# Cross-attention with low-rank adapters: adapters sent once, k/v weights and context in alternation, value steps inside the first keys

## The chip, the cores and the metric

The kernel runs on the 8 NeuronCores of one Trainium2 chip. Each core computes two of the 16 batch elements, on its own; no core waits for another. A core has TensorE (matmuls; PE in the profile), VectorE (DVE), ScalarE (ACT), GpSimd (POOL) and SyncE (SP, which here only issues DMAs), and 16 DMA engines. The metric is the device time of the slowest core in microseconds.

## The reference

Queries come from `x` (16 x 112 x 1024), keys and values from `ctx` (16 x 375 x 1024). Every projection is a linear layer with a low-rank adapter of rank 16. There are 32 query heads and 8 key/value heads of width 32.

```python
def lora_linear(x, W, A, B): return x @ W + 2.0 * (x @ A @ B)
q = lora_linear(x, Wq, Aq, Bq)               # 112 x 1024, 32 heads
k = lora_linear(ctx, Wk, Ak, Bk)             # 375 x 256, 8 heads, each serves 4 query heads
v = lora_linear(ctx, Wv, Av, Bv)             # 375 x 256
attn = softmax(q @ k.T / sqrt(32)) @ v
out = x + lora_linear(attn, Wo, Ao, Bo)
```

## The kernel before

**Split numbers.** Most matmuls take each fp32 operand as a high part (rounded, type fp32r) and a low part (the rest). ScalarE writes the high part, VectorE or GpSimd subtracts it from the raw value for the low part, and `mm3` (L486 to L488) makes three matmuls of it: high x high, high x low, low x high.

**Query projection.** `Wq` comes in 16 pieces `n` (8 chunks `k` of the 1024 input rows, two halves of columns), the first of them in two DMAs, so 17 loads of 128 partitions (L365); `x` comes in 8 chunks (L364). For each piece TensorE makes 12 matmuls of 224 columns (2 batch elements x 112 rows) into banks 0 to 3 of PSUM. ScalarE and VectorE split a piece (L732, L869), GpSimd the chunks of x (L445).

**Adapters.** For k and v the adapter is folded into the weights: `fold(k)` (L497) multiplies `akv_stack` by `bkv_stack` into a bank, and VectorE adds it to the raw weight chunk (`wkv_add`, L840). Then ScalarE (`kv_hi`, L753) and VectorE (`kv_lo`, L845) split the sum. For q the path is x A (`x_a`, L510 and L511, 16 matmuls), a turn through ScalarE and VectorE (L772, L901), and 8 matmuls with B (L542) onto the query banks. To get the three products in one matmul, the adapters lie stacked: copies of A and B side by side or one below the other, some as high parts, some as low parts. Before, the host sends all copies: `bkv` 96 x 512, `akv_t` 96 x 1024, `aq` 128 x 8 x 96, `bq` 96 x 1024 floats (192, 384, 384 and 384 KB), and `ao`, `bo` like `aq`, `bq` for the output. `ab_hi` (L723 to L725), `a_lo` (L858), `b_lo` (L863, for q on GpSimd, L448) fill the stacks.

**Order of loads (SP, one queue).** x and Wq in turn; `bkv` and `akv_t` after piece 9 (`KVAB_AFTER`), `aq` and `bq` after piece 11 (`QAB_AFTER`), then all 8 chunks of the k/v weights (256 KB each, L373), then 8 chunks of context for batch 0 (L376, 188 KB each), then 8 for batch 1.

**Order on TensorE.** Pieces 0 to 15, with folds after the pieces named in `FOLD_AFTER` and `x_a` after piece 14; the correction with B; eight keys steps of batch 0 (`keys(0, k)`, six matmuls of 376 columns each). Everything behind that follows `ORDER`, one list for all engines, made by spreading the steps of each kind evenly over hand-set `WINDOWS`. At its head stand the keys of batch 1 (`keys(1, k)`), the values (`values(p, i)`: three pairs `p` of token tiles, 16 steps each, three matmuls of 256 columns a step), and the raw scores for the maximum (`natural(u, p)`, L582: unit `u` is a half of the heads for one batch element; two matmuls into one of two scratch pairs of banks, then a VectorE reduction of 0.94 us over 750 columns, L925). `turn_max(u)` transposes a unit's maxima, ScalarE negates them (L800), and a DMA (L409) puts them as row 97 into the stacked queries. Only then the unit's scores run (`score`, L620), 12 a unit, with exp on ScalarE (L817), sums on GpSimd (L472, L478), weighted values and denominators (L633, L652), the reciprocal (L932), and the output projection (`o_step`, again L486 to L488).

**Stacks of q and k.** The scores are one matmul over 96 or 97 rows: three copies of a head's 32 rows (high, high or low). SP makes them with 12 DMAs for the queries (`stack_queries`, L385) and 12 for the keys of each batch (`stack_keys`, L394), waiting for the subtractions ahead of them, in its one queue; the DMA of the maxima of unit 0 stands behind the 12 of batch 1.

In `ORDER`, between the first raw scores of unit 0 and the first score, stand the last keys step, 15 more raw-score pairs and 30 value steps (all 16 of pair 0 and 14 of pair 1).

## Time and profile before

| what | value |
|---|---|
| median of 3 runs | 157.55 us (157.48 to 158.06) |
| profiled execution, slowest core (6) | span 156.8 us |
| all cores in it | 152.0 to 156.8 us |
| TensorE busy | 139.2 us (89% of the span) |
| TensorE weight loads | 110.3 us (70%) |
| VectorE, ScalarE, GpSimd busy | 94.3, 72.3, 73.3 us |
| DMA | 23.75 MB, mean 151 GB/s |

The span is the time from the first to the last instruction of a core; the profiled execution has no time of its own beside it, so its span stands against the median of the runs. Busy times overlap, so they don't add up to the span; what sets the end is read from the stretches and the chain of waits. "Idle before" in a row is the time for which the engine stood still just before that instruction, and the arrow names what released it. The granted clock is 1.00 for 2.4 GHz and 0.50 for 1.2 GHz. A count such as x4 behind one duration means that several instructions in a row are shown as one.

### The profile page before, as it was taken

How to read it: one execution, taken by the hardware profiler on the slowest of the kernel's cores; microseconds unless marked ns; L12 is line 12 of the kernel's file. 1: busy time of each engine (PE TensorE's matmuls, PEld its weight loads, DVE VectorE, ACT ScalarE, POOL GpSimd, SP SyncE). 2: the span in 40 equal slices, each digit the busy share in tenths (PEclk: the TensorE clock that was granted, in tenths of full speed). 3: DMA queues.
4: the chain of work that ended last, by engine and by line, in shares of the span. 5: the costliest groups of instructions: out<-in, count | busy, mean ns of one | idle time of the engine just before them, and what ended most of it. 6: DMA issues, size and time to landing. Idle time of an engine off the chain costs nothing.

```text
span 156.8 us, 2957 instructions; the slowest of 8 cores (152.0 to 156.8 us)
## 1 busy us (share of the span) xinstructions
PE 139.2 (89%) x868; PEld 110.3 (70%) x868; DVE 94.3 (60%) x114; ACT 72.3 (46%) x136; POOL 73.3 (47%) x61
## 2 busy tenths in 40 slices
PE   5989995769998998899989999986995999999991
PEld 4879984759896998998879973433663556637870
DVE  0256437697998207687847778855799248357011
ACT  1557375725996202015056652889495445601000
POOL 3023211440889999100004990799999915600000
PEclk9999999995999999999999999999998579999999
DMA  6799999999959987699506006967300000110011
GB/s 99 167 273 338 274 263 353 282 280 296 298 134 203 223 197 185 131 181 263 119 2 201 4 2 215 263 161 257 150 0 0 0 4 0 59 59 4 0 55 62
DMA packets 13742, 23.75 MB, mean 151 GB/s; under 512 B 1792, under 2 KB 8704, under 8 KB 13728
## 3 DMA queue, kind: packets, MB, share of 16 engines
q1 hardware_dynamic: 13728, 23.57, 56.1%
q8 instruction: 8, 0.13, 0.3%
q14 instruction: 6, 0.05, 0.1%
HBM read 17.56 MB, written 0.92 MB: 118 GB/s over the span
## 4 chain that ended last, share of the span: by engine, by line
PE 40%; SPq 26%; DMA 10%; DVE 9%; issue 8%; ACT 2%; POOL 2%; DVEq 0%; ACTq 0%; POOLq 0%
SPq L394 10%; DMA x_raw<-x_t 7%; SPq L385 6%; PE ps L620 6%; PE ps L486 5%; PE ps L488 5%; PE ps L487 5%; SPq L365 5%; PE ps L633 5%; PE ps L582 4%; PE ps L652 3%; DMA q_stack<-neg_max 3%; SPq L364 2%; POOL prob_sum L478 2%; DVE wq_lo L869 2%
## 5 line engine op out<-in xcount | busy, mean ns | idle before, releaser
L925 DVE TENSOR_REDUCE maxima<-ps 112x2 f32<-112x750 f32 x32 | 29.5, 935 | 15.3 <-PE ps L582 14.3
L817 ACT ACTIVATE probs<-ps 125x448 f32<-125x448 f32 x48 | 25.4, 543 | 22.0 <-PE ps L620 21.8
L472 POOL TENSOR_TENSOR prob_sum<-probs 125x448 f32<-125x448 f32 x16 | 20.2, 1293 | 31.3 <-ACT probs L817 31.3
L486 PE MATMUL ps<-x_hi,wq_hi 128*128 128x224 f32 x64 | 18.6, 291 | 3.8 <-DVE wq_lo L869 3.7
L454 POOL TENSOR_TENSOR ctx_lo<-ctx_raw,ctx_hi 128x376 fp32r<-128x376 f32 (+1 forms) x16 | 17.7, 1143 | 7.2 <-ACT ctx_hi L742 7.2
L869 DVE TENSOR_TENSOR wq_lo<-wq_raw,wq_hi 128x512 fp32r<-128x512 f32 (+1 forms) x17 | 13.4, 807 | 11.8 <-ACT wq_hi L732 11.5
L620 PE MATMUL ps<-q_stack,k_stack 97*125 97x448 f32 x48 | 19.0, 407 | 1.1 <-DMA q_stack<-neg_max 0.9
L487 PE MATMUL ps<-x_lo,wq_hi 128*128 128x224 f32 x64 | 17.9, 280 | 0.0
L488 PE MATMUL ps<-x_hi,wq_lo 128*128 128x224 f32 x64 | 17.9, 280 | 0.0
L582 PE MATMUL ps<-k_stack,q_stack 96*112 96x376 f32 x64 | 16.8, 343 | 1.3 <-DMA k_stack<-k_stage_lo 0.8
L932 DVE RECIPROCAL inverse<-ps 128x112 f32<-128x112 f32 x16 | 12.1, 814 | 7.7 <-PE ps L652 7.7
L486 PEld LDWEIGHTS ps<-x_hi,wq_hi 128*128 128x128 f32 x64 | 12.9, 201 | 5.4 <-issue 5.2
L445 POOL TENSOR_TENSOR x_lo<-x_raw,x_hi 128x224 fp32r<-128x224 f32 x7 | 5.5, 779 | 22.5 <-ACT x_hi L759 22.5
L620 PEld LDWEIGHTS ps<-q_stack,k_stack 97*125 97x125 f32 x48 | 9.2, 193 | 8.6 <-issue 7.6
L486 PE MATMUL ps<-wkv_hi,ctx_hi 128*125 128x256 f32 x48 | 13.7, 286 | 0.0
L487 PE MATMUL ps<-wkv_lo,ctx_hi 128*125 128x256 f32 x48 | 13.4, 280 | 0.0
L488 PE MATMUL ps<-wkv_hi,ctx_lo 128*125 128x256 f32 x48 | 13.4, 280 | 0.0
L486 PE MATMUL ps<-wo_hi,attn_hi 128*112 128x512 f32 x32 | 13.2, 414 | 0.0
L488 PE MATMUL ps<-wo_hi,attn_lo 128*112 128x512 f32 x32 | 12.8, 401 | 0.0
L487 PE MATMUL ps<-wo_lo,attn_hi 128*112 128x512 f32 x32 | 12.8, 399 | 0.0
L487 PEld LDWEIGHTS ps<-x_lo,wq_hi 128*128 128x128 f32 x64 | 12.7, 199 | 0.0
L488 PEld LDWEIGHTS ps<-x_hi,wq_lo 128*128 128x128 f32 x64 | 12.7, 199 | 0.0
(82 smaller groups left out, 289.7 us busy)
## 6 DMA issues: line engine op xcount, KB each, us to landing
wo_raw<-wo SPq DMA_DIRECT2D x8, 512.0 KB, 6.5
wq_raw<-wq SPq DMA_DIRECT2D x15, 256.0 KB, 7.5
wkv_raw<-wkv SPq DMA_DIRECT2D x8, 256.0 KB, 10.1
q_stack<-q_stage_hi SPq DMA_DIRECT2D x8, 224.0 KB, 3.9
...
```

Source lines behind the costliest of these rows:

```text
L394: sp.dma_start(kst[n * HD:(n + 1) * HD, j:NKV:JH, c0:c1].bitcast(F32), src[j * HD:(j + 1) * HD, :, c0:c1].bitcast(F32)).then_inc(k_in[b][j ...
L454: pool.tensor_tensor(ct_lo[:, k, c0:c1], ct_raw[:, k, c0:c1], ct_hi[:, k, c0:c1], ALU.subtract).then_inc(ct_lo_set, 1)
L472: pool.tensor_tensor(prob_sum[:, j, :], probs[:, first % SLOTS, j, :], probs[:, (first + 1) % SLOTS, j, :], ALU.add).then_inc(sum_half, 1)
L486: pe.matmul(dst, l_hi, r_hi, start=start, stop=False, skip_group_check=shared)
L487: pe.matmul(dst, l_hi, r_lo, start=False, stop=False, skip_group_check=shared)
L488: return pe.matmul(dst, l_lo, r_hi, start=False, stop=stop, skip_group_check=shared)
L582: mm = pe.matmul(ps[0:NQ, NAT_BANKS[n % 2][e], 0:NTE], qst[0:STK, h * JH + j, r, b, :], kst[0:STK, h * JH + j, cols], start=True, stop=True)
L620: pe.matmul(ps[0:TR, S_BANKS[s % 2], 0:QH], kst[0:STM, g, t0:t0 + TR], qst[0:STM, g, :, b, :], start=True, stop=True).then_inc(st_done, 1)
L817: act.activation(probs[:, n % SLOTS, j, :], ps[0:TR, S_BANKS[(NS * u + i) % 2], 0:QH], ACT.Exp, scale=SM).then_inc(exp_done, 1)
L869: dve.tensor_tensor(wq_lo[n][:, c0:c1], wq_raw[n][:, c0:c1], wq_hi[n][:, c0:c1], ALU.subtract).then_inc(wq_lo_set, 1)
L925: dve.tensor_reduce(maxima[:, u % 2, 2 * i:2 * i + 2], ps[0:NQ, bank:bank + 2, off:off + NT], AX.X, ALU.max).then_inc(max_done, 1)
L932: dve.reciprocal(inv[:, cols], ps[:, DEN_BANK, cols]).then_inc(inv_set, 1)
```

## The change

- **Adapters sent once.** `bkv` has 32 rows, `akv_t` 32, `bq` and `bo` 32, and `aq` and `ao` 48 columns a chunk instead of 96 (64, 128, 128 and 192 KB). ScalarE writes the high copies of the stack from the one that came: two copies each for `bkv`, `akv`, `b`; one for `a_stack` by a broadcast source. The low parts are subtracted from the raw rows and the first high copy.
- **Places in the queue.** `bkv` and `akv_t` come after piece 11, `aq` and `bq` after piece 15. K/v weight chunks and context chunks of batch 0 alternate. The two DMAs of piece 0 are issued by ScalarE, not SP.
- **Table load.** ScalarE copies four zeros of a small tile first, which has its table loaded before x is there.
- **Folds.** Two folds lie in the query projection (after pieces 14 and 15); each of the other six goes ahead of a keys step of batch 0, as `fold(k + 2)` ahead of `keys(0, k)`, into banks 5 and 7 in turn. `x_a` comes after piece 15.
- **Values of pair 0** leave `ORDER`: two steps go behind each keys step from k = 5 on, the other ten behind the last; they use bank 3. The windows of the pairs 1 and 2 change, so that `ORDER` now has 17 value steps between the first raw scores and the first score (16 of pair 1, one of pair 2).
- **ScalarE and VectorE** follow with their own order: context and k/v weights in turn, the four query copies and subtractions behind step 3.

```diff
@@ -63,16 +63,18 @@
-XA_BANK = 7
-FOLD_BANKS = (4, 5, 6, 4, 5, 6, 4, 5)
-V_BANKS = (6, 4, 5)
+XA_BANK = 4
+FOLD_BANKS = (5, 7, 5, 7, 5, 7, 5, 7)
+V_BANKS = (3, 4, 5)
...
-KVAB_AFTER = 9
-QAB_AFTER = 11
-FOLD_AFTER = (11, 12, 13, 14, 14, 15, 15, 15)
-XA_AFTER = 14
+ACT_LOADS = 2
+KVAB_AFTER = 11
+QAB_AFTER = 15
+FOLD_AFTER = (14, 15)
+Q_AFTER = 3
+V_EARLY = 5
@@ -84,7 +86,7 @@
-    "v": [(19.24, 26.92), (27.32, 36.82), (36.44, 48.84)],
+    "v": [(19.24, 33.82), (34.44, 48.84)],
@@ -126,8 +128,8 @@
-    v = [("v", p, i) for p in range(VP) for i in range(2 * KC)]
-    sequence([v[2 * KC * p:2 * KC * (p + 1)] for p in range(VP)], WINDOWS["v"])
+    v = [("v", p, i) for p in range(1, VP) for i in range(2 * KC)]
+    sequence([v[2 * KC * p:2 * KC * (p + 1)] for p in range(VP - 1)], WINDOWS["v"])
@@ -161,14 +163,14 @@
-    akv_t = dram_in("akv_t", [STK, H])
-    bkv = dram_in("bkv", [STK, 2 * KVW])
+    akv_t = dram_in("akv_t", [HD, H])
+    bkv = dram_in("bkv", [HD, 2 * KVW])
...
-    aq = dram_in("aq", [P, KC, LST])
-    bq = dram_in("bq", [LST, H])
+    aq = dram_in("aq", [P, KC, 3 * R])
+    bq = dram_in("bq", [HD, H])
...
-    ao = dram_in("ao", [P, KC, LST])
-    bo = dram_in("bo", [LST, H])
+    ao = dram_in("ao", [P, KC, 3 * R])
+    bo = dram_in("bo", [HD, H])
@@ -362,17 +366,18 @@
-        sp.dma_start(wq_raw[n][:, c0:c1], wq[h, k, :, c0:c1]).then_inc(wq_in[i], 16)
+        if i >= ACT_LOADS:
+            sp.dma_start(wq_raw[n][:, c0:c1], wq[h, k, :, c0:c1]).then_inc(wq_in[i], 16)
...
-    for k in range(KC):
-        sp.dma_start(wkv_raw[:, :, k, :], wkv[k]).then_inc(wkv_in[k], 16)
...
         for k in range(KC):
+            if b == 0:
+                sp.dma_start(wkv_raw[:, :, k, :], wkv[k]).then_inc(wkv_in[k], 16)
@@ -445,8 +451,7 @@
-    pool.tensor_tensor(b_st[2 * HD:3 * HD, :], b_raw[2 * HD:3 * HD, :], b_st[2 * HD:3 * HD, :], ALU.subtract
-                       ).then_inc(qab_lo, 1)
+    pool.tensor_tensor(b_st[2 * HD:3 * HD, :], b_raw[:, :], b_st[0:HD, :], ALU.subtract).then_inc(qab_lo, 1)
@@ -504,7 +510,7 @@
-        pe.wait_ge(qab_hi, 3)
+        pe.wait_ge(qab_hi, 4)
@@ -530,11 +536,10 @@
-        for f in range(KC):
+        for f in range(len(FOLD_AFTER)):
...
-        if n == XA_AFTER:
-            x_a()
+    x_a()
@@ -546,10 +551,8 @@
     def keys(b, k):
-        if k == 0:
...
-            pe.wait_ge(wkv_sum, max(f for f in range(KC)
-                                    if FOLD_BANKS[f] in K_BANKS[HALVES * b:HALVES * (b + 1)]) + 1)
+        if k == 0 and b:
+            pe.wait_ge(wkv_sum, KC)
@@ -571,6 +571,8 @@
+            if V_BANKS[0] in NAT_BANKS[n]:
+                pe.wait_ge(v_set, 1)
@@ -592,10 +594,12 @@
-        if i == 0:
+        if i == 0 and p == 0:
+            pe.wait_ge(q_lo_set, V_BANKS[0] - Q_BANK + 1)
+        elif i == 0:
...
-        if t // TC:
-            pe.wait_ge(ct_lo_set, KC + k + 1)
+        pe.wait_ge(wkv_lo_set, k + 1)
+        pe.wait_ge(ct_lo_set, KC * (t // TC) + k + 1)
@@ -690,6 +694,17 @@
+    for k in range(KC):
+        if k + len(FOLD_AFTER) < KC:
+            fold(k + len(FOLD_AFTER))
+        keys(0, k)
+        if k >= V_EARLY:
+            values(0, 2 * (k - V_EARLY))
+            values(0, 2 * (k - V_EARLY) + 1)
+    for k in range(KC - V_EARLY, KC):
+        values(0, 2 * k)
+        values(0, 2 * k + 1)
@@ -720,10 +735,13 @@
-        act.activation(a_st[:, :, :], a_raw[:, :, :], ACT.Copy, scale=LORA).then_inc(done, 1)
-        act.activation(b_st[:, :], b_raw[:, :], ACT.Copy).then_inc(done, 1)
-        act.activation(a_even[:, :, :].rearrange("p k (s e r) -> p (k s) e r", e=2, r=R)[:, :, 0, :],
-                       a_raw[:, :, :].rearrange("p k (s e r) -> p (k s) e r", e=2, r=R)[:, :, 0, :],
+        raw = a_raw[:, :, :].rearrange("p k (s r) -> p (k s) r", r=R)
+        act.activation(a_st[:, :, :].rearrange("p k (s e r) -> p (k s) e r", e=2, r=R),
+                       raw.unsqueeze(2).to_broadcast([P, 3 * KC, 2, R]), ACT.Copy, scale=LORA
+                       ).then_inc(done, 1)
+        act.activation(b_st[0:HD, :], b_raw[:, :], ACT.Copy).then_inc(done, 1)
+        act.activation(b_st[HD:2 * HD, :], b_raw[:, :], ACT.Copy).then_inc(done, 1)
+        act.activation(a_even[:, :, :].rearrange("p k (s e r) -> p (k s) e r", e=2, r=R)[:, :, 0, :], raw,
@@ -748,10 +766,19 @@
+    def v_out(p):
+        act.wait_ge(v_done, p + 1)
+        act.activation(v_sb[:, 2 * p:2 * p + 2, :].rearrange("p t n -> p (t n)"),
+                       ps[0:TR, V_BANKS[p], 0:2 * KVW], ACT.Copy).then_inc(v_set, 1)
...
+    for i, (n, c0, c1) in enumerate(WQ_PIECES[:ACT_LOADS]):
+        act.dma_start(wq_raw[n][:, c0:c1], wq[n % HALVES, n // HALVES, :, c0:c1]).then_inc(wq_in[i], 16)
+    act.wait_ge(tiny_set, 1)
+    act.activation(tiny[:, 4:8], tiny[:, 0:4], ACT.Copy).then_inc(tiny_set, 1)
@@ -760,29 +787,30 @@
         wq_split(i)
         if n == KVAB_AFTER + 1:
             act.wait_ge(kvab_in, 32)
-            act.activation(bkv_st[:, :], bkv_raw[:, :], ACT.Copy).then_inc(kvab_hi, 1)
-            act.activation(akv_st[:, :], akv_raw[:, :], ACT.Copy, scale=LORA).then_inc(kvab_hi, 1)
-        if n == QAB_AFTER + 1:
-            act.wait_ge(a_zeroed, 1)
-            act.wait_ge(warmed, 1)
-            ab_hi(qab_in, qab_hi)
-    for k in range(4):
+            act.activation(bkv_st[0:HD, :], bkv_raw[:, :], ACT.Copy).then_inc(kvab_hi, 1)
+            act.activation(akv_st[0:HD, :], akv_raw[:, :], ACT.Copy, scale=LORA).then_inc(kvab_hi, 1)
+            act.activation(bkv_st[HD:2 * HD, :], bkv_raw[:, :], ACT.Copy).then_inc(kvab_hi, 1)
+            act.activation(akv_st[2 * HD:STK, :], akv_raw[:, :], ACT.Copy, scale=LORA).then_inc(kvab_hi, 1)
+    act.wait_ge(a_zeroed, 1)
+    act.wait_ge(warmed, 1)
+    ab_hi(qab_in, qab_hi)
+    for k in range(2):
+        ctx_hi(0, k)
         kv_hi(k)
     act.wait_ge(xa_done, 1)
     act.activation(tq_st[:, :], ps[0:LST, XA_BANK, 0:ROWS], ACT.Copy).then_inc(xa_hi, 1)
-    for k in range(4):
+    for k in range(2, KC):
         ctx_hi(0, k)
-    for k in range(4, 7):
         kv_hi(k)
-    for i in range(2 * HALVES):
-        q_hi(i)
-    ctx_hi(0, 4)
-    kv_hi(7)
-    for k in range(5, KC):
-        ctx_hi(0, k)
-    for k in range(KC):
+        if k == Q_AFTER:
+            for i in range(2 * HALVES):
+                q_hi(i)
+    for k in range(2):
         ctx_hi(1, k)
     keys_hi(0)
+    for k in range(2, KC):
+        ctx_hi(1, k)
+    v_out(0)
     for kind, u, i in ORDER:
         if kind == "o_ab_hi":
@@ -883,30 +908,27 @@
         wq_split(i)
         if n == KVAB_AFTER + 1:
             dve.wait_ge(kvab_hi, 2)
-            dve.tensor_tensor(bkv_st[STACK_END, :], bkv_raw[STACK_END, :], bkv_st[STACK_END, :], ALU.subtract
+            dve.tensor_tensor(bkv_st[STACK_END, :], bkv_raw[:, :], bkv_st[0:HD, :], ALU.subtract
                               ).then_inc(kvab_lo, 1)
-            dve.scalar_tensor_tensor(out=akv_st[STACK_LO, :], in0=akv_raw[STACK_LO, :], scalar=LORA,
-                                     in1=akv_st[STACK_LO, :], op0=ALU.mult, op1=ALU.subtract
+            dve.scalar_tensor_tensor(out=akv_st[STACK_LO, :], in0=akv_raw[:, :], scalar=LORA,
+                                     in1=akv_st[0:HD, :], op0=ALU.mult, op1=ALU.subtract
                                      ).then_inc(kvab_lo, 1)
-        if n == QAB_AFTER + 1:
-            a_lo(qab_hi, qab_lo)
+    a_lo(qab_hi, qab_lo)
     wkv_add(0)
     wkv_add(1)
     kv_lo(0)
-    wkv_add(2)
-    wkv_add(3)
-    kv_lo(1)
-    kv_lo(2)
     dve.wait_ge(xa_hi, 1)
     dve.tensor_tensor(tq_st[STACK_LO, :], ps[STACK_LO, XA_BANK, 0:ROWS], tq_st[STACK_LO, :], ALU.subtract
                       ).then_inc(xa_lo, 1)
-    for k in range(4, KC):
+    wkv_add(2)
+    kv_lo(1)
+    for k in range(3, KC):
         wkv_add(k)
-    kv_lo(3)
-    for i in range(2 * HALVES):
-        q_lo(i)
-    for k in range(4, KC):
-        kv_lo(k)
+        kv_lo(k - 1)
+        if k == Q_AFTER + 1:
+            for i in range(2 * HALVES):
+                q_lo(i)
+    kv_lo(KC - 1)
     keys_lo(0)
     for kind, u, i in ORDER:
@@ -982,7 +1004,7 @@
-return np.ascontiguousarray(np.concatenate([a] * 6, axis=2))
+return np.ascontiguousarray(np.concatenate([a] * 3, axis=2))
```

## Rows read from the trace of the kernel before

**Rows 1.** spans and mean granted TensorE clock of the cores

```profile
core 6: 156.8 us, clock 0.967
```

**Rows 2.** busy time of each engine in stretches; then granted clock, DMA share, GB/s

```profile
14.00:20.00 6.00, 6.00 (x55) 6.00 (x55) 2.99 (x5) 2.68 (x5) 1.71 (x2) 1.00 1.02 291
...
36.00:38.00 2.00, 2.00 (x12) 2.00 (x12) 2.00 (x4) 1.23 (x2) 0.00 (x0) 0.50 1.02 300
...
42.00:52.00 10.00, 9.44 (x50) 8.36 (x51) 8.56 (x10) 8.04 (x19) 9.33 (x8) 1.00 0.80 186
...
80.00:100.00 20.00, 19.71 (x141) 14.88 (x139) 15.38 (x18) 11.23 (x23) 10.35 (x8) 1.00 0.35 103
```

**Rows 3.** timeline of TensorE: start, us, operation, count, idle before and its releaser

```profile
25.78 0.34 PE L486 MATMUL ps<-x_hi,wq_hi 128*128 128x224 f32 x1 [1.86 <-DVE wq_lo L869]
...
34.53 1.25 PE L497 MATMUL ps<-bkv_stack,akv_stack 96*128 96x512 f32 x2 [1.33 <-DVE wkv_raw L840]
35.58 0.39 PE L510 MATMUL ps<-x_hi,a_stack 128*96 128x224 f32 x1
...
38.57 0.34 PE L486 MATMUL ps<-x_hi,wq_hi 128*128 128x224 f32 x1
...
40.88 1.05 PE L542 MATMUL ps<-xa_stack,b_stack 96*128 96x224 f32 x8
42.12 0.41 PE L486 MATMUL ps<-ctx_hi,wkv_hi 128*128 128x376 f32 x1 [0.19 <-issue]
...
51.81 0.33 PE L486 MATMUL ps<-ctx_hi,wkv_hi 128*128 128x374 f32 x1
...
59.00 0.51 PE L582 MATMUL ps<-k_stack,q_stack 96*112 96x376 f32 x2
```

**Rows 4.** timeline of VectorE (maxima), and the chain of waits: start, us, what

```profile
63.81 7.28 DVE L925 TENSOR_REDUCE maxima<-ps 112x2 f32<-112x750 f32 x7 [1.16 <-PE ps L582]
...
58.85 1.09 SPq L394
...
66.14 0.60 SPq L394
...
74.14 4.63 DMA q_stack<-neg_max
```

**Rows 5.** timeline of all engines at the head

```profile
3.22 1.28 ACT L759 ACT_TABLE_LOAD   x1 [3.22 <-DMA x_raw<-x_t]
...
4.52 0.39 ACT L759 ACTIVATE x_hi<-x_raw 128x224 fp32r<-128x224 f32 x1
...
10.77 0.34 PE L486 MATMUL ps<-x_hi,wq_hi 128*128 128x224 f32 x1 [0.26 <-DVE wq_lo L869]
```

**Rows 6.** the weight loads' line alone: issue ns, first and last start, landing

```profile
L365 SPq DMA_DIRECT2D wq_raw<-wq x17: 417/444/738, 1.5 to 16.9; - x17
...
DMA to landing us min/median/max: 2.5/7.4/11.4
```

**Rows 7.** timelines of VectorE and GpSimd around the first keys

```profile
33.71 1.27 DVE L840 TENSOR_TENSOR wkv_raw<-ps,wkv_raw 128x512 f32<-128x512 f32 x2
...
43.16 2.21 DVE L875 TENSOR_TENSOR q_stage_lo<-ps,q_stage_hi 128x448 fp32r<-128x448 f32 x4
45.28 5.28 DVE L845 TENSOR_TENSOR wkv_lo<-wkv_raw,wkv_hi 128x512 fp32r<-128x512 f32 x4
...
30.64 2.60 POOL L448 TENSOR_TENSOR b_stack<-b_raw,b_stack 32x1024 fp32r<-32x1024 f32 x1 [0.20 <-POOL x_lo L445]
...
44.77 13.33 POOL L454 TENSOR_TENSOR ctx_lo<-ctx_raw,ctx_hi 128x376 fp32r<-128x376 f32 x12 [0.67 <-ACT ctx_hi L742]
```

**Rows 8.** timeline of ScalarE around the output adapter

```profile
105.55 1.04 ACT L724 ACTIVATE b_stack<-b_raw 96x1024 fp32r<-96x1024 f32 x1
...
110.99 0.55 ACT L817 ACTIVATE probs<-ps 125x448 f32<-125x448 f32 x1 [1.12 <-PE ps L620]
```

More of the change, by code:

```diff
@@ L561, in keys @@
                         mm.then_inc(k_done, 1)
-            for k in range(KC):
-                keys(0, k)
             def natural(u, p):
@@ L856, in a_lo @@
                 dve.wait_ge(ready, 1)
[L857 to L859 removed]
+                odd = a_st[:, :, :].rearrange("p k (s e r) -> p (k s) e r", e=2, r=R)[:, :, 1, :]
+                dve.scalar_tensor_tensor(out=odd, in0=a_raw[:, :, :].rearrange("p k (s r) -> p (k s) r", r=R), scalar=LORA,
+                                         in1=odd, op0=ALU.mult, op1=ALU.subtract).then_inc(done, 1)
             def b_lo(ready, done):
                 dve.wait_ge(ready, 2)
[L863 to L864 removed]
+                dve.tensor_tensor(b_st[STACK_END, :], b_raw[:, :], b_st[0:HD, :], ALU.subtract).then_inc(done, 1)
             def wq_split(i):
```

34 lines of the change are left out of this document (15 added, 19 removed).

## The prediction, made before the changed kernel was run

> **What bounds the kernel now.** I read the cores first: the slowest, core 6, sets the time, and all other numbers are its own [rows 1]. Its span is 156.8 us, the median of the runs 157.55 us, so 0.75 us lie outside the span; the sum below is made against 156.8 and the 0.75 is added back. Next the table of stretches [rows 2]. From 14 to 20 us TensorE has no idle time (55 matmuls in 6.00 us, so 0.109 us for one of 224 columns) while the DMA engines are full at 291 GB/s; from 42 to 52 TensorE, VectorE and ScalarE are busy 9.4, 8.6 and 8.0 of 10 us; from 80 to 100 TensorE works 19.71 of 20 us. The reader is to see three regimes: loads first, VectorE beside TensorE in the middle, TensorE alone after that. The PE timeline then gives the marks of the path [rows 3]: x A at 35.58, the last weight piece at 38.57, the correction with B at 40.88, keys of the first batch 42.12, keys of the second 51.81, first raw scores for the maximum 59.00. The chain of waits ends this part with the transposed maxima landing and the first score matmul, 79.12 [rows 4].
>
> **Step 1, the head.** ScalarE loads its table for 1.28 us only after x has landed, and its first copy starts at 4.52 [rows 5]. With the load done early that copy can start at about 3.3. But TensorE works without gaps only from 10.77, where it still waited for weights [rows 5], and these come sooner only by the issues that SP is spared (two, of 0.42 us at least [rows 6]). I take 0.5 us, between 0 (DMA engines as slow to start as now) and 1.2 (the whole table load). The Trainium skill (ScalarE: Activation LUTs, What ACT_TABLE_LOAD costs) adds a drain of about 1.38 us to the load; the copy in rows 5 follows the load with no such gap, and even by that page the load would end near the landing of x, so the step would be worth somewhat less.
>
> **Step 2, adapters once.** Ahead of the last query weight lie now 192+384+384+384 KB of adapters, afterwards 64+128 KB: 1,152 KB less. The last piece is issued at 16.9 and lands up to 11.4 us later, at 28.3 [rows 6]; at 285 KB/us (the 291 GB/s of rows 2) 1,152 KB are 4.0 us, so it lands near 24.3. TensorE then no longer waits for it: pieces 2 to 15 are 14 x 12 x 0.109 = 18.3 us after 10.77. I add 0.3 for small waits, 0.2 for the one fold between them, and 0.6 because ScalarE now makes four adapter copies instead of two between pieces 12 and 13 (1.04 us for 1,024 columns [rows 8], half of that for 512: 3.1 instead of 1.6 us), and take off the 0.5 of step 1: the last piece ends at 29.7, the second fold at 29.9. The waits of 1.86 and 1.33 us in rows 3 are gone.
>
> x A is behind all pieces now. It waits for GpSimd's low part of B, 2.60 us [rows 7], which starts when ScalarE, last of all, has copied A and B after the weights, by my estimate near 28.0 (weights at 26.2, then 0.8 and 1.0): x A starts at 30.7. It takes 16 x 0.11 = 1.8 us at 2.4 GHz; rows 3 show 3.0 us because the clock stood at 1.2 GHz then [rows 2]. Its turn through ScalarE and VectorE (two operations of 224 columns at 0.39 [rows 5] and the hand-overs, an estimate of 1.1 us) was hidden under the last piece and three folds; that cover is gone and TensorE idles for it. The correction takes 1.2 (40.88 to 42.12). Keys start at 30.7+1.8+1.1+1.2 = 34.8 instead of 42.12: **7.3 us earlier**.
>
> **Step 3, where most of that goes.** The keys step can't run at TensorE's pace (8 x 1.03 us, from the seven steps between 51.81 and 59.00 [rows 3], + 6 folds of 0.22 + 6 value steps of 0.36, by columns from 0.109 for 224, = 11.7 us). Six of eight folds are now inside it, and each must pass fold, VectorE's add, ScalarE's copy, VectorE's subtraction before its own keys step. After 34.8 VectorE has 6 adds of 0.64, 7 subtractions of 0.60 to 0.69 when alone, and 4 query subtractions of 0.55 [rows 7] = 10.4 us. The four query subtractions stand together ahead of step 4, and TensorE waits some 2 us there. The first round trip costs 1.7. GpSimd's context subtractions collide with VectorE's: with both at it, four of VectorE's took 5.28 us, 1.32 each, and twelve of GpSimd's 13.33 [rows 7]. GpSimd is fed only about half the time here, so I add 3.3 of the 5 us that full collision would cost: 10.4+1.7+3.3 = 15.4, first keys done at **50.2** instead of 51.8. Bounds: 46.5 (TensorE's pace) and 52.6 (full collision, 51.9, and one more VectorE turn of 0.7 lost at the query block).
>
> **Step 4, to the first score.** Ten of the sixteen steps of the first value pair still stand before the second keys: 10 x 0.36 = 3.6, so these start at 53.8 (+2.0), and the first raw scores at 53.8+7.2 = 61.0 (+2.0). From there 20.1 us passed before to the first score. Then 30 value steps lay in between and SP's queue was late; now 17, and VectorE paces: maxima at 0.94 to 1.04 us each (seven in 7.28 [rows 4]). Count from 61.0: first maximum and the two key subtractions 3.2, seven maxima 6.8, turning the maxima 1.0, five more maxima before the last but one scratch bank is free 5.5, a raw score and a value step 0.7: 17.2 us. First score at **78.2** instead of 79.1: 0.9 earlier. SP is just behind: keys subtracted at +3.2, twelve stack DMAs of 0.65 = 7.9, the maxima 0.6 and 4.6 to land [rows 4] = +16.3, and is hidden by 0.9 us.
>
> **Step 5, after it.** Three value steps fewer stand behind the first score (15 instead of 18): 3 x 0.36 = 1.1 us, and there TensorE is the bound [rows 2]. The output adapter's B needs one more ScalarE copy of 1.04 us; 1.12 us of idle follow soon [rows 8]: 0 to 1.0, I take 0.3. The smaller load of it is hidden already. What clock the changed idle times will get I can't say; a spell at 1.2 GHz in the keys stretch costs up to 2 us, none costs nothing, and I take 0.4 for it. The spread of the cores I leave as it is.
>
> **Sum:** -0.9 - 1.1 + 0.3 + 0.4 = -1.3 us: span 155.5, time **156.2 us**.
>
> **Rivals.**
> - *TensorE's clock falls in the keys stretch.* In the kernel before it idled 1.33 us at 33.2 and then ran at 1.2 GHz through 36 to 38 [rows 2, 3]. Afterwards it idles about 0.5 before x A, 1.1 behind it and 2 us at keys step 4. Four us at half speed lose 2.0, of which 0.4 is in the sum: 157.8, no change. Against it: the idle of 1.86 us before 25.78 [rows 3] was followed by no fall on this core. Chance 0.15.
> - *GpSimd's lock takes the whole gain (slower).* Place: first keys. If every one of the seven subtractions meets one of GpSimd's and one turn more is lost, keys end at 52.6, 2.4 later than taken: 158.6. It is slower than before by more than 0.5% from an end of 52.4 on. For it: in rows 7 each of four met one. Against: ScalarE feeds GpSimd only after each VectorE add. Chance 0.10.
> - *SP's queue bounds the first score.* The issue of a stack took 1.09 us at 58.85 and 0.60 at 66.14 [rows 4]. At 1.05 each the twelve take 12.6 us instead of 7.9, less 0.9 of cover: +3.8, 160.0 us. It needs full DMA engines at 64 to 72 us, and the query stacks have then been gone for long. Chance 0.08.
> - *More is kept.* If VectorE meets GpSimd seldom (keys done at 48.0) and no clock falls, 2.2+0.4 us more come back: 153.6 to 154.5. Chance 0.12.
> - *The narrow adapters load slowly.* The sum counts adapters by their bytes. If 32 partitions get under half the rate of the rest, the k/v adapters' 192 KB and B's 128 KB, 1.1 us in the sum, take 2.9 us, and what comes ahead of the last weights takes 1.1 more, of which 0.8 pass through ScalarE's adapter copies to x A: 157.0, no change by the measure below. The Trainium skill (Advanced Engine Details and Errata, DMA Bandwidth Details) has 16 ports of 27.2 GB/s with 8 partitions each; by it 32 partitions take 109 GB/s, and the time would be the same 157.0. Chance 0.05.
>
> **How the numbers follow.** The forecast has 0.50. Less than 0.5% (0.8 us) is about what can't be told from no change: faster is under 156.8, slower over 158.3. Faster: 0.46 of the forecast's 0.50 and 0.12 = 0.58. No change: the rest of it, clock and ports = 0.24. Slower: 0.18. The range goes to 154.2 below and 158.6 above, into the cases on both sides; the forecast's own is 155.2 to 157.0.
>
> **What would show it.** Head: the table load before 3 us, x A near 31 with the clock at 2.4 GHz, first keys matmul at 34 to 36 (before 42.12). Middle: second keys at 53 to 55, later than before although the first keys began 7 us sooner; in the first keys TensorE waits for the low part of the k/v weights, longest at step 4. First raw scores at 60 to 62, TensorE waiting for maxima behind it, first score at 77.5 to 79. I am wrong if first keys end before 48 or after 52, if the first score waits for the landing of the maxima again, or if the stretch behind the first score is no longer TensorE's.

## The result: 0.6% slower, where 0.9% faster was forecast

| | before | changed |
|---|---|---|
| median of the runs beside each other | 157.32 us (20 runs) | 158.2 us (20 runs, 156.56 to 160.72) |
| ratio changed / before | | 1.0058, 95% interval 1.0032 to 1.0084 |
| median over cores and runs of a core's span | 154.0 us | 154.4 us |
| time outside the longest span, median | 1.57 us | 1.88 us |
| slowest core of the profile shown | 156.8 us (core 6) | 156.3 us (core 7) |

The forecast was 156.2 us in a range of 154.2 to 158.6: 158.2 lies inside the range and on the other side of "no change". In some executions the cores of one die run slower at a lower clock; the ratios, the core spans and the times outside the spans of the experiments leave those out. The row of the kernel before for spans and for the time outside them comes from its runs beside the experiments. The execution in the profile after took 158.16 us. Its cores:

```profile
core 2: 153.8 us, clock 0.989
...
core 4: 154.5 us, clock 0.963
...
core 6: 154.7 us, clock 0.962
core 7: 156.3 us, clock 0.978
```

Core 6, on which the whole sum had been made, is 2.1 us shorter (156.8 in [rows 1]). But core 4 went from 152.0 to 154.5 and core 7 from 153.8 to 156.3. So no single core will do, and the table below has, for each profiled execution, the median over the eight cores of the start of five pieces of work in the timeline of TensorE. One execution of before beside many is some 0.6 us late (its median span is 154.6, that of all runs 154.0), so differences under a microsecond between two lines of this table say little; the last three columns come from all timed runs.

| kernel | first keys | second keys | first raw scores | first score | core span | outside | ratio to before, 95% interval |
|---|---|---|---|---|---|---|---|
| before | 41.6 | 51.2 | 58.4 | 77.6 | 154.0 | 1.57 | 1 |
| changed | 35.5 | 54.6 | 61.8 | 78.5 | 154.4 | 1.88 | 1.0058 (1.0032 to 1.0084) |
| changed, again | 34.9 | 54.1 | 61.2 | 77.9 | 154.2 | 1.87 | 1.0035 (0.9985 to 1.0086) |

The first keys start 6 us sooner and the first score 0.9 us **later** (the forecast had 0.9 us earlier). The timeline of TensorE on core 6, against [rows 3] (the columns are the same):

```profile
26.16 0.34 PE L491 MATMUL ps<-x_hi,wq_hi 128*128 128x224 f32 x1 [1.30 <-DVE wq_lo L894]
...
31.15 0.31 PE L516 MATMUL ps<-x_hi,a_stack 128*96 128x224 f32 x1 [0.25 <-issue]
...
34.10 1.12 PE L547 MATMUL ps<-xa_stack,b_stack 96*128 96x224 f32 x8 [1.08 <-DVE xa_stack L921]
...
35.30 0.34 PE L491 MATMUL ps<-ctx_hi,wkv_hi 128*128 128x376 f32 x1
...
43.39 0.41 PE L491 MATMUL ps<-ctx_hi,wkv_hi 128*128 128x376 f32 x1 [1.83 <-DVE wkv_lo L871]
...
50.77 0.28 PE L491 MATMUL ps<-wkv_hi,ctx_hi 128*125 128x256 f32 x1
...
55.04 0.33 PE L491 MATMUL ps<-ctx_hi,wkv_hi 128*128 128x374 f32 x1
```

Up to 35.30 this is the forecast (x A 30.7, keys 34.8), half a microsecond late. The one long wait of the first keys is at step 4, behind the query block, 1.83 us. From 35.30 to the second keys at 55.04 pass 19.7 us; in [rows 3] it was 9.7. The same core's VectorE shows what that delay is worth:

```profile
51.09 1.07 DVE L878 TENSOR_TENSOR k_stage_lo<-ps,k_stage_hi 128x376 fp32r<-128x376 f32 x2 [3.23 <-ACT k_stage_hi L766]
62.84 0.94 DVE L947 TENSOR_REDUCE maxima<-ps 112x2 f32<-112x750 f32 x1 [10.67 <-PE ps L584]
...
64.91 2.69 DVE L947 TENSOR_REDUCE maxima<-ps 112x2 f32<-112x750 f32 x3
67.75 1.78 DVE L947 TENSOR_REDUCE maxima<-ps 112x2 f32<-112x750 f32 x2 [0.16 <-PE ps L584]
69.72 1.78 DVE L947 TENSOR_REDUCE maxima<-ps 112x2 f32<-112x750 f32 x2 [0.18 <-PE ps L584]
```

and in the kernel before, the same view:

```profile
59.61 0.94 DVE L925 TENSOR_REDUCE maxima<-ps 112x2 f32<-112x750 f32 x1 [6.41 <-PE ps L582]
```

VectorE has 0.94 us of work for each pair of raw scores, and from the first pair on it works nearly without a gap; these maxima set the first score. Before them it stands idle until TensorE delivers raw scores: 6.41 us before, 10.67 us now, 4.3 us more. TensorE spends the extra time on value steps, which nobody needs yet: twelve of them, from 50.77 to 55.04, stand between the last step of the first keys and the second keys (the two behind keys step 7 and the block of ten). The stretches of core 6 after, against [rows 2] (us, busy time with count of PE, PEld, DVE, ACT, POOL, then clock, DMA share, GB/s):

```profile
14.00:20.00 6.00, 6.00 (x56) 6.00 (x55) 3.32 (x6) 3.84 (x7) 1.63 (x2) 1.00 1.02 292
36.00:38.00 2.00, 1.73 (x10) 1.38 (x10) 2.00 (x4) 1.41 (x3) 0.46 (x1) 1.00 1.06 299
42.00:52.00 10.00, 8.61 (x48) 8.54 (x49) 5.33 (x10) 4.98 (x11) 4.86 (x5) 0.83 0.94 197
...
80.00:100.00 20.00, 19.88 (x134) 14.22 (x133) 15.70 (x18) 11.21 (x22) 11.38 (x8) 1.00 0.42 137
```

From 42 to 52 VectorE is busy 5.3 us where it was 8.6, GpSimd 4.9 where it was 9.3; the regime "all engines full" is gone, and the clock is 0.83, as on six of the eight cores (1.00 on all in the kernel before). From 80 us on nothing has changed: TensorE is full.

### The profile page after: what moved, and what is told of

It reads as the page before. It is cut to its first block, busy times and chain, and to the rows that moved or that the text cites. A ratio compares the mean times of both kernels' runs of the same rounds, so it can differ in the third digit from the quotient of the medians.

```text
span 156.3 us, 3045 instructions; the slowest of 8 cores (153.8 to 156.3 us)
## 1 busy us (share of the span) xinstructions
PE 137.2 (88%) x868; PEld 109.2 (70%) x868; DVE 90.1 (58%) x114; ACT 76.5 (49%) x141; POOL 73.2 (47%) x62
## 4 chain that ended last, share of the span: by engine, by line
PE 57%; DVE 12%; issue 9%; SPq 7%; DMA 6%; ACT 3%; POOL 3%; DVEq 0%; ACTq 0%; POOLq 0%
PE ps L491 12%; PE ps L492 11%; PE ps L493 11%; PE ps L584 8%; DMA wq_raw<-wq 6%; PE ps L624 4%; SPq L370 4%; PE ps L637 4%; PE ps L656 3%; DVE maxima L947 3%; POOL prob_sum L483 3%; SPq L368 2%; DVE attn_lo L964 2%; DVE wo_lo L968 2%; DVE inverse L954 1%
## 5 line engine op out<-in xcount | busy, mean ns | idle before, releaser
L477 POOL TENSOR_TENSOR prob_sum<-probs 125x448 f32<-125x448 f32 x16 | 21.2, 1354 | 27.9 <-ACT probs L843 27.8
L459 POOL TENSOR_TENSOR ctx_lo<-ctx_raw,ctx_hi 128x376 fp32r<-128x376 f32 (+1 forms) x16 | 16.6, 1063 | 11.5 <-ACT ctx_hi L760 11.3
L492 PE MATMUL ps<-x_lo,wq_hi 128*128 128x224 f32 x64 | 18.6, 291 | 0.0
L493 PE MATMUL ps<-x_hi,wq_lo 128*128 128x224 f32 x64 | 18.5, 290 | 0.0
L624 PE MATMUL ps<-q_stack,k_stack 97*125 97x448 f32 x48 | 18.2, 391 | 0.2 <-ACT probs L843 0.2
L894 DVE TENSOR_TENSOR wq_lo<-wq_raw,wq_hi 128x512 fp32r<-128x512 f32 (+1 forms) x17 | 11.4, 677 | 9.8 <-ACT wq_hi L750 9.6
L584 PEld LDWEIGHTS ps<-k_stack,q_stack 96*112 96x112 f32 x64 | 9.4, 175 | 6.2 <-issue 6.0
L491 PE MATMUL ps<-ctx_hi,wkv_hi 128*128 128x376 f32 (+1 forms) x32 | 11.5, 360 | 2.4 <-DVE wkv_lo L871 2.4
L492 PEld LDWEIGHTS ps<-x_lo,wq_hi 128*128 128x128 f32 x64 | 13.4, 210 | 0.0
L493 PEld LDWEIGHTS ps<-x_hi,wq_lo 128*128 128x128 f32 x64 | 13.4, 209 | 0.0
```

The lines of the kernel that those rows point to most:

```text
L459: pool.tensor_tensor(ct_lo[:, k, c0:c1], ct_raw[:, k, c0:c1], ct_hi[:, k, c0:c1], ALU.subtract).then_inc(ct_lo_set, 1)
L477: pool.tensor_tensor(prob_sum[:, j, :], probs[:, first % SLOTS, j, :], probs[:, (first + 1) % SLOTS, j, :], ALU.add).then_inc(sum_half, 1)
L491: pe.matmul(dst, l_hi, r_hi, start=start, stop=False, skip_group_check=shared)
L492: pe.matmul(dst, l_hi, r_lo, start=False, stop=False, skip_group_check=shared)
L493: return pe.matmul(dst, l_lo, r_hi, start=False, stop=stop, skip_group_check=shared)
L584: mm = pe.matmul(ps[0:NQ, NAT_BANKS[n % 2][e], 0:NTE], qst[0:STK, h * JH + j, r, b, :], kst[0:STK, h * JH + j, cols], start=True, stop=True)
```

## The experiments

Four questions were open after the result: what the head is worth (1), what the value steps of pair 0, which now stand ahead of the second keys, cost (2), what the first keys lose to VectorE (3), what the adapters and the order of loads give, each alone (4).

### 1. The head and the time outside the spans

`e1_again`: the changed kernel as it is. 

> The changed kernel itself, beside the others. Theory A (ScalarE's DMA queue costs time outside the spans): its time lies 1.8 to 1.9 us over its longest core span, as in the profiled execution (158.16 against 156.3), and its ratio to the kernel before is 1.004 to 1.008. Theory B (the loss is inside the span, from the middle of the kernel): same ratio, but the kernel before has the same distance between time and span.

`e1_sp_loads`:

```diff
-ACT_LOADS = 2
+ACT_LOADS = 0
```

> The changed kernel with its two first weight loads issued by SP again; ScalarE issues no DMA. Theory A: 0.6 us less than the changed kernel, all of it outside the spans; distance between time and longest span 1.2 to 1.3 us. The first piece comes up to 0.9 us later, of which at most 0.5 us reach the end. Theory B: no gain, 0 to 0.5 us slower than the changed kernel by the later head.

`e1_act_loads`, in the kernel before:

```diff
+ACT_LOADS = 2
...
+if i >= ACT_LOADS:
     sp.dma_start(wq_raw[n][:, c0:c1], ...)
...
+for i, (n, c0, c1) in enumerate(WQ_PIECES[:ACT_LOADS]):
+    act.dma_start(wq_raw[n][:, c0:c1], ...)
```

> The kernel before with only this edit: ScalarE issues the two DMAs of piece 0. Theory A: 0.6 us more outside the span and 0 to 0.5 us less inside: 1.000 to 1.004 of before. Theory B: 0 to 0.5 us faster, 0.997 to 1.000.

`e1_table`, in the kernel before:

```diff
+pool.memset(tiny[:, :], 0.0).then_inc(tiny_set, 1)
...
+act.wait_ge(tiny_set, 1)
+act.activation(tiny[:, 4:8], tiny[:, 0:4], ACT.Copy).then_inc(tiny_set, 1)
```

> The kernel before with only this edit: a copy of four zeros has the ScalarE table loaded before x lands. Both theories: the first copy of x starts near 3.3 instead of 4.5 us, TensorE's first real matmul 1 us sooner, and nothing of it is left at the first keys matmul, as weights bound the head: within 0.3 us of before.

`e3_old_head`: both of these in the kernel before. 

> The kernel before with both edits at the head, the two loads issued by ScalarE and the table load directly behind them. Of interest is the time outside the longest span, 1.87 us in the changed kernel, 1.53 with its loads on SP, 1.56 before, and 1.59 with either edit alone in the kernel before. If the pair of them makes it, it is 1.85 to 1.90 here and the median core span is unchanged at 153.6 to 154.1; if it needs something else of the changed kernel, it stays at 1.55 to 1.60.

| kernel | first copy of x | first keys | first score | core span | outside | ratio, 95% interval |
|---|---|---|---|---|---|---|
| before | 4.54 | 41.6 | 77.6 | 154.0 | 1.57 | 1 |
| changed | 4.07 | 35.5 | 78.5 | 154.4 | 1.88 | 1.0058 (1.0032 to 1.0084) |
| changed, loads on SP | 3.24 | 35.6 | 78.6 | 154.5 | 1.53 | 1.0043 (0.9988 to 1.0098) |
| before + ScalarE loads | 5.44 | 40.7 | 77.3 | 153.6 | 1.59 | 1.0006 (0.9963 to 1.0049) |
| before + table load | 3.28 | 40.2 | 76.7 | 153.6 | 1.59 | 1.0005 (0.9950 to 1.0060) |
| before + both | 4.05 | 40.2 | 76.6 | 153.2 | 1.59 | 0.9990 (0.9952 to 1.0029) |

The head edits move the time by nothing that these runs can tell, though the core spans are 0.3 to 0.9 us shorter. The head of the changed kernel:

```profile
1.06 0.88 ACTq L779 DMA_DIRECT2D wq_raw<-wq  x2
...
2.03 1.28 ACT L781 ACT_TABLE_LOAD   x1 [2.03 <-POOL tiny L440]
...
3.33 0.20 ACT L781 ACTIVATE tiny<-tiny 128x4 f32<-128x4 f32 x1
...
4.23 0.39 ACT L786 ACTIVATE x_hi<-x_raw 128x224 fp32r<-128x224 f32 x1 [0.70 <-DMA x_raw<-x_t]
```

The table is loaded at 3.31, but x lands only at 4.2: on this core the first copy comes 0.3 us sooner than the 4.52 of [rows 5], not 1.2. The column "first copy of x" (medians of eight cores) says why: **the two head edits work against each other**. With the table load alone the copy starts at 3.28, the 1.2 us of the forecast; with ScalarE's two loads alone it starts at 5.44, 0.9 us later than before, because x lands later. In the kernel before x had landed when the table load began, at 3.22 [rows 5]; with the loads on ScalarE the same row stands here:

```profile
4.15 1.28 ACT L763 ACT_TABLE_LOAD   x1 [4.15 <-DMA x_raw<-x_t]
```

Why x lands later beside loads from a second queue, no run here separates. None of this reaches the time. (The copy at 3.33 starts 0.02 us after the table load ends; the drain of about 1.38 us in the Trainium skill, ScalarE: Activation LUTs, What ACT_TABLE_LOAD costs, does not show behind this load. The measurement decides.)

The third question of this group was the 0.31 us by which the time outside the spans grew. Theory A had expected 0.6 us of it, and the loads alone to bring it in the kernel before; theory B had expected none. It is there with ScalarE's two loads and gone with the same loads on SP, but it does not come in the kernel before with the same loads, nor with loads and table. Two more kernels, the old order with adapters sent once and loads on ScalarE (without the table load), and the changed one without the table load:

> The old order with the adapters sent once, and the two head loads issued by ScalarE. Of interest is the time outside the longest span: 1.85 to 1.90 us if adapters sent once and loads on ScalarE make it together, 1.52 to 1.60 if the order has a part in it.

> The changed kernel without the table load at the head. Outside the longest span 1.85 to 1.90 us if the table load has no part in it, 1.52 to 1.60 if it has. The core spans stay at 154.0 to 154.6.

Outside: 1.50 us (one run) and 1.55 us; the second has core spans of 154.3 and a ratio of 0.9970 (0.9913 to 1.0026). Every kernel with all three, new order with adapters once, ScalarE's loads and the table load, has 1.85 to 1.91 (five sets of runs of four kernels); each of the eleven kernels that lack one has 1.50 to 1.61. Whether the order has a part in it is not shown: no kernel with the old order, adapters once, ScalarE's loads and the table load was run, so the expectation of `e4_once_act` is not settled by it. Which part of the device's work these 0.3 us are, no profile here shows; that stays open.

### 2. The value steps ahead of the second keys

`e2_v_back`, in the changed kernel: all sixteen steps of pair 0, the six inside the first keys too, back in `ORDER` and in bank 6, with the windows as before.

```diff
-V_BANKS = (3, 4, 5)
+V_BANKS = (6, 4, 5)
-    "v": [(19.24, 33.82), (34.44, 48.84)],
+    "v": [(19.24, 26.92), (27.32, 36.82), (36.44, 48.84)],
...
-                if k >= V_EARLY:
-                    values(0, 2 * (k - V_EARLY))
-                    values(0, 2 * (k - V_EARLY) + 1)
-            for k in range(KC - V_EARLY, KC):
-                values(0, 2 * k)
-                values(0, 2 * k + 1)
...
```

> The changed kernel, with the first value pair taken out of the alternation with the context splits and put back behind the scores, where it stood before. Theory V: the second keys start 5.0 us earlier than in the changed kernel (48.3 to 49.8 on a core where they were 54.8), the first raw score 4.2 us earlier, the first score 1.5 to 3.0 us earlier (75.5 to 77 for 78.5), because the maxima of the first keys' scores then bound it, and the end comes 1.3 to 2.4 us earlier: a ratio to before of 0.990 to 0.996. Rival D: the score is set by VectorE, GpSimd and the loads behind the first keys, and the value steps only filled idle time of TensorE, so the first score and the end stay within 0.5 us of the changed kernel's, and the ratio stays at 1.002 to 1.007. Rival T (the values were hidden work that now comes on top at the end): 0.5 to 1% slower than the changed kernel.

`e3_old_v_early`, the reverse, in the kernel before (all sixteen steps behind the first keys, none inside them):

```diff
-V_BANKS = (6, 4, 5)
+V_BANKS = (3, 4, 5)
...
 for k in range(KC):
     keys(0, k)
+for i in range(2 * KC):
+    values(0, i)
```

> The suspected cost put into the kernel before, and nothing else: the first value pair, in the bank it has in the changed kernel, is issued between the first and the second keys. Theory V: 16 steps of three matmuls at about 0.41 us each come ahead of the second keys, so these start 6 to 7 us later than before (57 to 58 for 51.2), the first raw score at 64 to 65, and as in the changed kernel the stretch from there to the first score shrinks only from 19.2 to about 16.7, so the first score comes 3.5 to 4.5 us later (81 to 82) and the time is 1.7 to 2.7% longer. Rival D (the place of the values does not matter, since TensorE has as much idle time later): first score within 1 us of 77.6 and the time within 0.6% of before.

`e4_ten_behind`, in the changed kernel: the ten steps directly behind the second keys.

```diff
-for k in range(KC - V_EARLY, KC):
-    values(0, 2 * k)
-    values(0, 2 * k + 1)
...
 if kind == "k":
     keys(u, i)
+    if i == KC - 1:
+        for n in range(2 * (KC - V_EARLY), 2 * KC):
+            values(0, n)
...
```

> The changed kernel, with the ten value steps that stand ahead of the second keys put directly behind them (behind the first pair of raw scores, ahead of the second pair, which needs the bank). If what counts is when the raw scores can run, nothing is gained: second keys about 3.5 to 4 us earlier than in the changed kernel (50.7 to 51.2), the second pair of raw scores as late as before, first score 78.0 to 78.8, median core span 153.9 to 154.6 (154.3 in the changed kernel). If what counts is how early the second keys are staged, since their copies and splits sit in ScalarE's and VectorE's queues among the maxima, the span comes to 152 to 153.

| kernel | second keys | first raw scores | first score | core span | ratio, 95% interval |
|---|---|---|---|---|---|
| changed, values back | 49.3 | 57.0 | 75.5 | 151.8 | 0.9881 (0.9814 to 0.9947) |
| before, values early | 56.1 | 63.3 | 80.0 | 156.1 | 1.0143 (1.0093 to 1.0192) |
| changed, ten steps behind the second keys | 51.0 | 58.2 | 78.8 | 154.7 | 1.0051 (1.0009 to 1.0094) |

The one edit turns the changed kernel from 0.6% slower to 1.2% faster: core spans 2.6 us shorter, a little more than expected. The same edit the other way round costs the kernel before 2 us; its first score comes 2.4 us later, less than the 3.5 to 4.5 expected: the 16 steps took 5.7 us and not 6 to 7, and in this execution the first keys came 0.8 us sooner than in the one of before. And the third kernel tells what about the second keys' place matters. They come 3.6 us sooner there and nothing is gained. VectorE of its core 4:

```profile
58.82 0.94 DVE L947 TENSOR_REDUCE maxima<-ps 112x2 f32<-112x750 f32 x1 [7.13 <-PE ps L584]
...
64.82 4.59 DVE L947 TENSOR_REDUCE maxima<-ps 112x2 f32<-112x750 f32 x5 [3.85 <-PE ps L584]
```

The ten steps now stand between the first pair of raw scores and the second. The idle time is only cut in two: 7.13 + 3.85 = 10.98 us, against 10.67 in the changed kernel. With the values back (core 2) it is

```profile
58.28 0.94 DVE L938 TENSOR_REDUCE maxima<-ps 112x2 f32<-112x750 f32 x1 [6.94 <-PE ps L584]
...
60.37 8.31 DVE L938 TENSOR_REDUCE maxima<-ps 112x2 f32<-112x750 f32 x8
```

6.94 us, and behind it eight maxima in 8.31 us. What counts is when VectorE gets its stream of raw scores. A block of value steps in front of the first or of the second pair costs its full length. Spread among the pairs, where TensorE would in part wait for VectorE anyway, the steps cost about half of it or less: the stretch from first raw score to first score holds 30 of them in the kernel before and with the values back, 17 in the changed one, and takes 19.2, 18.5 and 16.7 us (medians), so 13 steps of 0.36 us, 4.7 us, cost 1.8 to 2.5 us there.

### 3. What the first keys lose

`e2_fold_four`, in the changed kernel:

```diff
 x_a()
+fold(2)
+fold(3)
 pe.wait_ge(xa_lo, 1)
...
-if k + len(FOLD_AFTER) < KC:
-    fold(k + len(FOLD_AFTER))
+if k + 4 < KC:
+    fold(k + 4)
```

> The changed kernel, with four folds of the query projection ahead of the correction with B instead of two, so that TensorE has work in the 1.1 us that it waits for xa_stack, and each keys step then finds its fold two steps further ahead. Theory V: the two folds fill the idle 1.08 us and take some 0.3 us of waits out of the first keys: second keys and first score 1.0 to 1.3 us earlier, end 0.8 to 1.3 us earlier, a ratio to the kernel before of 0.997 to 1.000. Rival D: keys steps wait for VectorE's splits, which are not earlier; the idle time reappears inside the first keys, and the ratio stays at 1.003 to 1.007.

Second keys 53.2 (54.6), first score 77.1 (78.5), core span 153.3, ratio 0.9977 (0.9937 to 1.0016). Two folds in the idle 1.08 us behind x A are worth 1.1 to 1.4 us: VectorE gets its adds while it would else wait, and each keys step finds its fold ready. Some cores ran part of these stretches at 1.2 GHz, so like should stand beside like: from first to second keys the changed kernel takes 18.8 us on cores at 2.4 GHz all the way and 19.6 to 19.8 on those with a fall, this one 16.9 and 18.5. That is 1.9 and 1.3 us, of which the two folds themselves, 0.22 us each, are 0.4; the rest is waiting that is gone. So part of the first keys' length is the round trip fold, add, copy, subtraction, started too late. The wait behind VectorE's query block stays, now ahead of a fold whose bank VectorE has not read yet (core 3):

```profile
41.15 0.47 PE L503 MATMUL ps<-bkv_stack,akv_stack 96*128 96x512 f32 x1 [1.96 <-DVE wkv_raw L868]
```

### 4. Adapters and order, each alone

`e2_before_once`: the kernel before with the adapters sent once and stacked on chip (the hunks of `dram_in`, `ab_hi`, `a_lo`, `b_lo` and the k/v stacks), old order and old head. 

> The kernel before, with only the adapters changed: three copies sent instead of six, the k/v adapters once instead of three times, and the stacks copied on chip by ScalarE and GpSimd; the order of TensorE's work and of the weights is the old one. Theory V (the ten steps of the first value pair, which the new order puts ahead of the second keys, use up what the earlier start gains): with the old order nothing is put ahead, so the few microseconds by which the first keys start earlier reach the second keys whole. x A then ends near 32 to 33 us on the middle core (35.4 before), the second keys near 49 (51.3 before), the first score near 75.5 to 76.5 (77.6 before), and the time is 0.8 to 1.5% shorter. Rival D (an earlier start is always eaten by the work of VectorE in the first keys, whose folds and splits come no faster): second keys at 50.5 to 51.3 and a time within 0.5% of before. Rival C (the copies on ScalarE and GpSimd are dear by themselves): 0.3 to 0.8% longer than before, with GpSimd's rows later at the first folds.

`e3_order_alone`: `e2_v_back` with these hunks taken back, so new order, new head, full adapters. 

> The changed kernel with the first value pair back behind the scores, and with the adapters sent in full again, six copies of q and three of k/v, without the copies on chip: what is left is the order (weights and context alternating, a fold ahead of each keys step, adapters later) and the head. Theory V with the gain from the order: the median core span stays at 151.8 to 152.8, 1.2 to 2.2 us shorter than before, the first keys start at 36 to 37, and sending the adapters once is worth 0 to 1 us. Rival A (the adapters sent once make the gain and the order adds it only in company): core spans of 153.3 to 154.3 and the first keys at 38 or later.

| | old order | new order, values back |
|---|---|---|
| adapters in full | 154.0 us core span | 156.0 us; ratio 1.0132 (1.0087 to 1.0178) |
| adapters once | 153.5 us; ratio 0.9991 (0.9951 to 1.0031) | 151.8 us; ratio 0.9881 (0.9814 to 0.9947) |

Both expectations missed: neither part is worth anything alone. In the old order, adapters once bring 0.5 us; in the new order they bring 4.2, because there x A stands behind all weights and adapters, and starts at 34.0 with full adapters and 31.0 with small ones. The new order alone costs 2 us: keys start 3.4 us sooner than before (38.2), but six folds have moved into them, and they take 13.8 us instead of 9.6, so the second keys are late at 52.0. ScalarE of that kernel's core 6, at the copy from which x A follows:

```profile
28.35 0.84 ACT L730 ACTIVATE a_stack<-a_raw 128x768 fp32r<-128x768 f32 x1 [2.00 <-DMA b_raw<-bq]
```

In the changed kernel the same copy starts at 26.45 and waits for nothing:

```profile
26.45 0.83 ACT L739 ACTIVATE a_stack<-a_raw 128x768 fp32r<-128x768 f32 x1
```

TensorE of the kernel with the order alone, after the turn of x A and at keys step 4, on core 6, has the same two waits as the changed kernel, only later:

```profile
38.19 1.12 PE L547 MATMUL ps<-xa_stack,b_stack 96*128 96x224 f32 x8 [1.08 <-DVE xa_stack L908]
...
47.48 0.52 PE L492 MATMUL ps<-ctx_hi,wkv_hi 128*128 128x376 f32 x1 [1.82 <-DVE wkv_lo L857]
```

### 5. The version that follows

`e2_both_sp`, and once more as `e3_both_again`: values back, four folds ahead, loads on SP. 

> The changed kernel with both edits, the first value pair back behind the scores and four folds ahead, and with all loads issued by SP (the two of ScalarE went along with 0.35 us outside the spans). Theory V: the sum of the two is 3.9 us by the rows if nothing else gets late, less 1 to 1.5 us that SP's transposing transfers for the second block take back, so the core spans are 2.0 to 3.5 us shorter than in the changed kernel, and with the 0.35 us outside the ratio to before is 0.975 to 0.987. Rival D: no more than 0.5 us of the core spans and 0.35 us outside, a ratio of 0.999 to 1.003.

 

> The kernel with the first value pair back behind the scores, four folds ahead and all loads on SP once more, for a narrower interval: core spans of 150.8 and 1.55 outside give a ratio of 0.976 to 0.986.

Ratios 0.9818 (0.9759 to 0.9876) and 0.9796 (0.9747 to 0.9845): **about 2% faster than before**, 154.9 and 154.3 us beside 157.4. Both ratios lie where they were expected. Core spans 150.8 and 150.5, outside 1.55 and 1.61; in the first run first keys 35.4, second keys 48.0, first raw scores 55.8, first score 74.1. In the second run, VectorE of core 6:

```profile
56.70 0.94 DVE L940 TENSOR_REDUCE maxima<-ps 112x2 f32<-112x750 f32 x1 [6.96 <-PE ps L586]
57.80 1.05 DVE L871 TENSOR_TENSOR k_stage_lo<-ps,k_stage_hi 128x374 fp32r<-128x374 f32 x2 [0.16 <-ACT k_stage_hi L760]
58.79 0.94 DVE L940 TENSOR_REDUCE maxima<-ps 112x2 f32<-112x750 f32 x1
60.58 7.28 DVE L940 TENSOR_REDUCE maxima<-ps 112x2 f32<-112x750 f32 x7 [0.85 <-PE ps L586]
```

The first maximum comes 2.9 us sooner than the 59.61 of before, with about the same idle time ahead of it (6.96 and 6.41): the gain ahead of the first keys reaches it.

## Why the prediction was wrong, step by step

In short: nearly all of the forecast's own marks were met. **The step that failed is the comparison in step 4**, "78.2 instead of 79.1: 0.9 earlier", and with it the base of the sum: marks and span of the slowest core of one execution, and 0.75 us outside the span. Measured were +0.9 us at the first score of the median core, 156.3 us for the slowest core where the sum had 155.5, and 1.88 us outside.

- **Step 1 (0.5 us).** The table load came early, but ScalarE's two loads, priced as a gain, had x land 0.9 us later (first copy 5.44 with them alone, 3.28 with the table load alone, 4.54 before): 0.3 us at the first copy of core 6, and nothing measurable of the time.
- **Step 2 (first keys at 34.8).** Held: 35.3 on core 6, 35.5 on the median core. The turn of x A took 1.08 us (taken: 1.1). ScalarE's four adapter copies ahead of the late pieces cost more than the 0.6 taken: TensorE waits 1.30 us at 26.16, for a piece that ScalarE took up only behind the last of them.

```profile
21.26 0.62 ACT L790 ACTIVATE bkv_stack<-bkv_raw 32x512 fp32r<-32x512 f32 x1
21.79 1.04 ACT L791 ACTIVATE akv_stack<-akv_raw 32x1024 fp32r<-32x1024 f32 x1
22.85 0.63 ACT L792 ACTIVATE bkv_stack<-bkv_raw 32x512 fp32r<-32x512 f32 x1
23.51 1.06 ACT L793 ACTIVATE akv_stack<-akv_raw 32x1024 fp32r<-32x1024 f32 x1
24.59 0.63 ACT L750 ACTIVATE wq_hi<-wq_raw 128x512 fp32r<-128x512 f32 x1
```

  "7.3 us earlier" held only for core 6, by 6.8; the median core gained 6.1.
- **Step 3 (first keys done at 50.2).** On the median core the last keys step ends at 50.4, near it. Of the parts, the wait at step 4 held (2 taken, 1.83 measured), but the collision with GpSimd did not come: the subtractions of the k/v weights took 0.68 us each, where [rows 7] had 1.32.

```profile
42.56 0.68 DVE L871 TENSOR_TENSOR wkv_lo<-wkv_raw,wkv_hi 128x512 fp32r<-128x512 f32 x1
43.16 0.68 DVE L866 TENSOR_TENSOR wkv_raw<-ps,wkv_raw 128x512 f32<-128x512 f32 x1
43.76 0.68 DVE L871 TENSOR_TENSOR wkv_lo<-wkv_raw,wkv_hi 128x512 fp32r<-128x512 f32 x1
...
45.65 0.69 DVE L866 TENSOR_TENSOR wkv_raw<-ps,wkv_raw 128x512 f32<-128x512 f32 x1 [1.21 <-PE ps L503]
```

  The 3.3 us set down for it went elsewhere: to late folds (with four ahead 1.3 to 1.9 us came back, experiment 3), and on six cores to a clock of 1.2 GHz, 0.9 us. On core 6 six matmuls with 376 columns took 1.9 us there (45.34 to 47.22), where they take 1.03 at 2.4 GHz. The sum was about right, its reasons were not. The last row shows the late folds: VectorE idles 1.21 us until TensorE, at 1.2 GHz, has made one (0.56 us on core 3, at 2.4 GHz).
- **Step 4 (second keys 53.8, first raw scores 61.0, first score 78.2).** The forecast of the new marks was off by 0.8, 0.8 and 0.3 us (medians 54.6, 61.8, 78.5), and 17.2 us between the last two against 16.7. Most of the 0.8 is a miscount: behind the last keys step stand twelve value steps, not ten, 4.3 us instead of 3.6. **What failed is the mark it was held against**: "was 79.12". That is core 6, the latest of the eight in this execution; the median core had its first score at 77.6 and core 4 at 75.9. Of these 1.5 us, 0.6 were there at the first raw scores (59.00, median 58.4): on core 6, as on 2 and 7, x A ran at 1.2 GHz and took 3.0 us. The other 0.9 us are a wait for the landing of the maxima, which only cores 1, 3 and 6 had:

```profile
79.12 0.44 PE L620 MATMUL ps<-q_stack,k_stack 97*125 97x448 f32 x1 [0.91 <-DMA q_stack<-neg_max]
```

  The changed kernel starts x A with the clock at 2.4 GHz on every core, and no core of it waits for the maxima's landing: it took away from core 6 what only it and its like had lost; on the others there was little of it to gain. So -0.9 became +0.9 on the median core, and -0.3 on core 6 (78.82).
- **Step 5 (-0.4 in all).** From first score to end the median core took 77.0 us before and 76.1 after: -0.9, a little more than taken. With +0.9 up to it, the two executions have the same median span, 154.6; all runs together have 154.0 and 154.4. "The spread of the cores I leave as it is" fell: 152.0 to 156.8 before, 153.8 to 156.3 after, in these two executions.
- **Outside the spans** the sum kept its 0.75 us, a difference between one execution's span and a median of other runs. In runs that have both, it is 1.57 before and 1.88 after; +0.31 us was no term of the sum. With +0.4 on the median core span that is 0.7 of the 0.9 us by which the kernel is slower; the rest is within the interval. The forecast's 2.0 us too little are 0.8 in the slowest span and 1.1 outside it. In runs of the kernel before the slowest core takes 155.7 us in the median, not the 156.8 of the one execution that the sum began from.
- **Rivals.** The clock's fall came on six of eight cores (three in the second profile of this kernel, two with the loads on SP, four without the table load). It cost 0.9 us up to the second keys, not 2.0, and it is not the cause of the result: with the loads on SP only two cores had it, and first score and core span are 78.6 and 154.5 all the same. GpSimd's lock and SP's queue did not come: no wait for the landing of the maxima stands at the first score. Nor did the narrow adapters come true: B, issued at 16.6, landed 8.2 us later, at 24.8, and ScalarE took it up at 27.2, so its landing was on no path. The rival that did happen, value steps ahead of the raw scores at their full price, was counted in the sum (+3.6 us), but I did not ask what the kernel would be without them: its core spans are 2.6 us shorter.
